# Query items moved to odd steps in one attention layer, queries projected 512 columns at a time in the next

### What is the reference?

```python
def layer0(x):                                   # 8 heads of 64 channels
    n = group_norm(x, gn_w, gn_b)
    q, k, v = split_heads(einsum('dc,bchw->bdhw', qkv_w, n))
    attn = softmax(einsum('bnchw,bncyx->bnhwyx', q, k) / sqrt(C))
    o = einsum('bnhwyx,bncyx->bnchw', attn, v)
    return einsum('dc,bchw->bdhw', out_w, o) + out_b + x
def layer1(x):                                   # one head of 512 channels
    h = group_norm(x, gn_scale, gn_bias)
    q, k, v = conv1x1(h, wq, bq), conv1x1(h, wk, bk), conv1x1(h, wv, bv)
    attn = softmax(einsum('bci,bcj->bij', q, k) * C ** -0.5)
    return x + conv1x1(einsum('bcj,bij->bci', v, attn), wp, bp)
```

### What was edited?

In the first layer `BESIDE` lists what the steps t = 0 to 7 of head pairs 1 to 3 project: a pair (pairs ahead, item). The last two query items of the pair itself, Q + 2 and LATE, move from t = 2 and 4 to t = 1 and 3, and two key items of the next pair move to t = 2 and 4; the last pair has no next one, so it projects in t = 1 and 3 in place of t = 2 and 4. On VectorE, in odd steps, the maxima of head 0 are issued ahead of the reciprocal of head 1 of the step before. In the second layer the queries are projected for 512 positions at a time, in two pieces of two row tiles, each in a whole PSUM slot; that happens after unit 1 and at the end of the image for the next one, instead of after each unit. The query buffers hold 512 columns instead of 256, and one buffer is allocated in another place.

```diff
@@ -560,7 +560,7 @@
 
         FIRST = (K, K + 1, Q, Q + 1, K + 2, K + 3, Q + 2, LATE)
         NEXT = (*KS, Q, Q + 1)
-        BESIDE = (1, K), (1, K + 1), (0, Q + 2), (1, K + 2), (0, LATE), (1, K + 3), (1, Q), (1, Q + 1)
+        BESIDE = (1, K), (0, Q + 2), (1, K + 1), (0, LATE), (1, K + 2), (1, K + 3), (1, Q), (1, Q + 1)
         ITEMS = PAIRS * len(FIRST)
 
         def items_at(s, last):
@@ -1143,10 +1143,12 @@
                 for s in range(LAG, STEPS + LAG):
                     c = s - LAG
                     turn_los(c, 0)
-                    if LAG < s <= STEPS:
+                    if LAG < s <= STEPS and s % 2 == 0:
                         inverses(s - 1, 1)
                     if s < STEPS:
                         maxima(s, 0)
+                    if LAG < s <= STEPS and s % 2 == 1:
+                        inverses(s - 1, 1)
                     turn_los(c, 1)
                     if s < STEPS:
                         inverses(s, 0)
@@ -1247,15 +1249,15 @@
 
         n_his = (n_hi, sb("n1_hi", [P, KT, N], F32R))
         n_los = (n_lo, sb("n1_lo", [P, KT, N], F32R))
-        q_hi = sb("q1_hi", [P, KT, QU], F32R)
-        q_lo = sb("q1_lo", [P, KT, QU], F32R)
+        pt_hi = sb("pt1_hi", [P, JT, QU], F32R)
         x_in = sb("x1_in", [P, 2, N])
         y = sb("y", [P, 2, KT, QU])
         w_g = [w_bc[kt // 2][:, kt % 2] for kt in range(KT)]
         v_hi = sb("v1_hi", [P, JT, C], F32R)
         v_lo = sb("v1_lo", [P, JT, C], F32R)
+        q_hi = sb("q1_hi", [P, KT, HALF], F32R)
+        q_lo = sb("q1_lo", [P, KT, HALF], F32R)
         probs = sb("probs1", [P, PROBS, N])
-        pt_hi = sb("pt1_hi", [P, JT, QU], F32R)
         pt_lo = sb("pt1_lo", [P, JT, QU], F32R)
         dot = sb("key_bias_dot", [P, N])
         key_bias = sb("key_bias", [P, JT])
@@ -1289,21 +1291,22 @@
         mix_added = sem("mix1_added")
         U = UNITS
         MEANS_AT, VARS_AT = 1, 2
+        NEXT_Q_AT = 1
         DOTS = 2 * KT
 
         def order(last):
             items = [("V", 0), ("V", 1)]
             for s in range(U):
                 items += [("S", s, 0), ("S", s, 1)]
-                if s + 1 < U:
-                    items.append(("Q", s + 1))
+                if s == NEXT_Q_AT:
+                    items += [("Q", 1, 0), ("Q", 1, 1)]
                 if s == 0:
                     items += [("V", 2), ("V", 3)]
                 if not last and s in (MEANS_AT, VARS_AT):
                     items.append(("GN", s))
-            return items if last else items + [("Q", U)]
-
-        pre = [("Q", U)]
+            return items if last else items + [("Q", 2, 0), ("Q", 2, 1)]
+
+        pre = [("Q", 2, 0), ("Q", 2, 1)]
         ring = Slots(pre, order(False), ("V", "Q", "S"), ("V", "Q", "GN"))
         ring_last = Slots(pre, order(True), ring.act_kinds, ring.dve_kinds, ring)
 
@@ -1362,19 +1365,21 @@
 
         @block.tensor
         def _(pe):
-            def project_q(u, at, par, ms=range(KT)):
-
-                cols = slice((u % U) * QU, (u % U + 1) * QU)
-                for m in ms:
-                    for kt in range(KT):
-                        rows = slice(m * P, (m + 1) * P)
-                        mm = three(nc, slot[:, at, m * QU:(m + 1) * QU], w_g[kt][:, 0, rows], w_g[kt][:, 1, rows],
-                                   n_his[par][:, kt, cols], n_los[par][:, kt, cols], kt == 0, kt == KT - 1)
+            def project_q(half, m, at, par):
+
+                cols = slice(half % 2 * HALF, (half % 2 + 1) * HALF)
+                rows = slice(m * P, (m + 1) * P)
+                for kt in range(KT):
+                    mm = three(nc, slot[:, at, m % 2 * HALF:(m % 2 + 1) * HALF], w_g[kt][:, 0, rows], w_g[kt][:, 1, rows],
+                               n_his[par][:, kt, cols], n_los[par][:, kt, cols], kt == 0, kt == KT - 1)
                 return mm
 
             pe.wait_ge(norm.lo_done, B * KT + KT)
             pe.wait_ge(g_loaded, 32)
-            project_q(U, 0, 0).then_inc(slot_full, 1)
+            for m in range(KT):
+                mm = project_q(2, m, m // 2, 0)
+                if m % 2 == 1:
+                    mm.then_inc(slot_full, 1)
             for kt in range(KT):
                 pe.wait_ge(m_loaded[kt], 16)
 
@@ -1412,10 +1417,10 @@
                     if t == 0 and half == 0 and u == 0:
                         pe.wait_ge(act_released, r.act_before(b))
                         pe.wait_ge(dve_released, r.dve_before(b))
-                    elif t == 0 and half == 0:
-                        pe.wait_ge(act_released, r.act_done(b, ("Q", u)))
-                        pe.wait_ge(dve_released, r.dve_done(b, ("Q", u)))
-                    qs = slice(t * P, (t + 1) * P)
+                    elif t == 0 and half == 0 and u == NEXT_Q_AT + 1:
+                        pe.wait_ge(act_released, r.act_done(b, ("Q", 1, 1)))
+                        pe.wait_ge(dve_released, r.dve_done(b, ("Q", 1, 1)))
+                    qs = slice((u % 2 * TILES + t) * P, (u % 2 * TILES + t + 1) * P)
                     cols = slice(half * HALF, (half + 1) * HALF)
                     for kt in range(KT):
                         mm = three(nc, slot[:, r.slot(("S", u, t)), cols], q_hi[:, kt, qs], q_lo[:, kt, qs],
@@ -1460,9 +1465,14 @@
                         if s >= 1:
                             turn_item(s - 1, a)
                         scores(s, a // 2, a % 2)
-                    if s + 1 < U:
-                        r.wait_free(pe, act_released, dve_released, b, ("Q", s + 1))
-                        project_q(s + 1, r.slot(("Q", s + 1)), par).then_inc(slot_full, 1)
+                    if s == NEXT_Q_AT:
+                        for m in range(KT):
+                            piece = ("Q", 1, m // 2)
+                            if m % 2 == 0:
+                                r.wait_free(pe, act_released, dve_released, b, piece)
+                            mm = project_q(1, m, r.slot(piece), par)
+                            if m % 2 == 1:
+                                mm.then_inc(slot_full, 1)
                     if s == 0:
                         project_v(2)
                         project_v(3)
@@ -1473,13 +1483,15 @@
                     if s >= 1:
                         mixes(s - 1)
                 if not last:
-                    r.wait_free(pe, act_released, dve_released, b, ("Q", U))
                     pe.wait_ge(norm.lo_done, b * KT + (B * KT + 2 * KT))
                 for a in range(TURNS):
                     turn_item(U - 1, a)
                     if not last:
-                        mm = project_q(U, r.slot(("Q", U)), 1 - par, [a])
-                        if a == KT - 1:
+                        piece = ("Q", 2, a // 2)
+                        if a % 2 == 0:
+                            r.wait_free(pe, act_released, dve_released, b, piece)
+                        mm = project_q(2, a, r.slot(piece), 1 - par)
+                        if a % 2 == 1:
                             mm.then_inc(slot_full, 1)
                 mixes(U - 1)
 
@@ -1487,14 +1499,15 @@
 
         @block.scalar
         def _(act):
-            def q_his(at):
-                for m in range(KT):
-                    done = nc.scalar.activation(q_hi[:, m], slot[:, at, m * QU:(m + 1) * QU], ACT.Identity,
+            def q_his(piece, at):
+                for m in (2 * piece, 2 * piece + 1):
+                    done = nc.scalar.activation(q_hi[:, m], slot[:, at, m % 2 * HALF:(m % 2 + 1) * HALF], ACT.Identity,
                                                 bias=turned[:, T_KBQ, m:m + 1])
                 done.then_inc(act_released, 1)
 
-            act.wait_ge(slot_full, 1)
-            q_his(0)
+            for piece in range(2):
+                act.wait_ge(slot_full, piece + 1)
+                q_his(piece, piece)
 
             def body(b, par, last):
                 r = ring_last if last else ring
@@ -1536,9 +1549,10 @@
                         next_norm(2)
                         next_norm(3)
                     exponentials(s, 1)
-                    if s + 1 < U:
-                        act.wait_ge(slot_full, r.full(b, ("Q", s + 1)))
-                        q_his(r.slot(("Q", s + 1)))
+                    if s == NEXT_Q_AT:
+                        for piece in range(2):
+                            act.wait_ge(slot_full, r.full(b, ("Q", 1, piece)))
+                            q_his(piece, r.slot(("Q", 1, piece)))
                     if s == 0:
                         v_his(2)
                         v_his(3)
@@ -1548,17 +1562,18 @@
                 for a in range(TURNS):
                     turn_his(U - 1, a)
                 if not last:
-                    act.wait_ge(slot_full, r.full(b, ("Q", U)))
-                    q_his(r.slot(("Q", U)))
+                    for piece in range(2):
+                        act.wait_ge(slot_full, r.full(b, ("Q", 2, piece)))
+                        q_his(piece, r.slot(("Q", 2, piece)))
 
             over_pairs(act, body)
 
```

(23 more changed lines are left out.)

### What did one profiled run look like?

One profiled execution on the slowest core, in us unless ns is written; L12 is line 12 of the kernel. 1 busy time (PEld: TensorE's weight loads), 2 busy tenths in 40 slices (PEclk: granted clock), 3 DMA queues, 4 the chain that ended last, 5 costly groups with the idle time before them and its releaser, 6 DMA issues. The chain is left out here.

```text
span 3421.9 us, 59026 instructions
## 1 busy us (share of the span) xinstructions
PE 3364.7 (98%) x22656; PEld 3043.3 (89%) x22656; DVE 2063.2 (60%) x3485; ACT 1838.3 (54%) x3537; POOL 1098.6 (32%) x1044
## 2 busy tenths in 40 slices
PE   8999999999999999999999999999999999999999
PEld 5998898898898898899889889889999999989998
DVE  3786687587488488578668758743443434434333
ACT  2787588488488488578668748822222222222221
POOL 2345245245245334434524524512021120202200
PEclk9999999999999999999999999999999999999999
DMA  9343433433532533524343343231121211112101
GB/s 346 93 105 99 133 93 97 142 84 89 161 87 75 154 94 86 160 77 108 102 126 100 91 147 81 70 134 56 56 75 38 74 50 62 64 48 75 50 25 38
DMA packets 203191, 329.08 MB, mean 96 GB/s; under 512 B 23584, under 2 KB 154784, under 8 KB 200864
## 3 DMA queue, kind: packets, MB, share of 16 engines
q1 hardware_dynamic: 202912, 325.30, 32.3%
HBM read 178.41 MB, written 46.14 MB: 66 GB/s over the span
## 5 line engine op out<-in xcount | busy, mean ns | idle before, releaser
L1186 POOL TENSOR_SCALAR probs<-probs,inverse 128x1024 f32<-128x1024 f32 x512 | 576.3, 1126 | 1103.5 <-DVE inverse L1101 1103.5
L1105 DVE TENSOR_TENSOR pt_lo<-turn,pt_hi 128x512 fp32r<-128x512 f32 x1024 | 700.8, 685 | 97.0 <-ACT pt_hi L1000 76.7
L1000 ACT ACTIVATE pt_hi<-turn 128x512 fp32r<-128x512 f32 x1024 | 611.5, 597 | 147.5 <-PE turn L858 128.3
L992 ACT ACTIVATE probs<-slot,neg_max 128x1024 f32<-128x1024 f32 x512 | 569.8, 1113 | 206.6 <-DVE neg_max L1095 206.6
L858 PE MATMUL turn<-tables,probs 128*128 128x128 f32 x4096 | 618.0, 273 | 27.8 <-POOL probs L1186 18.4
L1095 DVE TENSOR_REDUCE neg_max<-slot 128x1 f32<-128x1024 f32 x512 | 619.2, 1211 | 1.2
L858 PEld LDWEIGHTS turn<-tables,probs 128*128 128x128 f32 x4096 | 487.4, 141 | 114.2 <-POOL probs L1186 25.2
L874 PE MATMUL mix<-pt_hi,vt 128*128 128x256 f32 x2048 | 494.2, 322 | 0.9 <-DVE stage L1075 0.2
L874 PE MATMUL mix<-pt_lo,vt 128*128 128x256 f32 x2048 | 410.5, 281 | 0.0
L1698 POOL TENSOR_SCALAR probs<-probs,inverse 128x1024 f32<-128x1024 f32 x64 | 71.9, 1124 | 915.8 <-DVE inverse L1617 915.8
L874 PEld LDWEIGHTS mix<-pt_lo,vt 128*128 128x128 f32 x2048 | 315.2, 189 | 0.0
(11 more groups left out here) (160 smaller groups left out, 6767.0 us busy)
## 6 DMA issues: line engine op xcount, KB each, us to landing
q_both<-stage SPq DMA_DIRECT2D x496, 128.0 KB, 2.4
x_in<-x SPq DMA_DIRECT2D x88, 512.0 KB, 4.3
w_b<-w_split_dram SPq DMA_DIRECT2D x64, 512.0 KB, 4.2
w_a<-w_split_dram SPq DMA_DIRECT2D x64, 512.0 KB, 4.8
k_both<-stage SPq DMA_DIRECT2D x256, 64.0 KB, 2.0
x_in<-x SPq DMA_DIRECT2D x64, 256.0 KB, 4.0
probs<-x SPq DMA_DIRECT2D x32, 512.0 KB, 4.0
x<-probs SPq DMA_DIRECT2D x32, 512.0 KB, 5.5
```

The costliest lines, as they stand in the source:

```text
L992: nc.scalar.activation(probs[:, k, :], slot[:, r.slot(("S", i, e)), :], ACT.Exp, bias=neg_max[:, k:k + 1], accum_out=total[:, k:k + 1]).th ...
L1000: nc.scalar.activation(pt_hi[:, a], turn[:, a % 2], ACT.Copy).then_inc(turn_hi, 1)
L1105: nc.vector.tensor_tensor(pt_lo[:, a], turn[:, a % 2], f(pt_hi[:, a]), ALU.subtract).then_inc(turn_lo, 1)
L1186: nc.gpsimd.tensor_scalar(probs[:, k, :], probs[:, k, :], inverse[:, k:k + 1], 1.0, ALU.mult, ALU.mult).then_inc(probs_ready, 1)
```

### How long did it take before?

| what | before |
|---|---|
| median of 3 runs | 3424.42 us (3422.54 to 3425.76) |
| profiled execution, its own time | 3424.2 us |
| span of its trace | 3421.9 us |
| PE (TensorE matmul) busy | 3364.7 us, 98% |
| PEld (weight load) busy | 3043.3 us, 89% |
| DVE (VectorE) busy | 2063.2 us, 60% |
| ACT (ScalarE) busy | 1838.3 us, 54% |
| POOL (GpSimd) busy | 1098.6 us, 32% |

### What was expected?

TensorE was taken to bound both layers, so only fewer or shorter matmuls or its gaps could move the end. 3424.4 - 7.7 (second layer) - 6 (first layer) = 3410.7 us, predicted as 3411 us, range 3402 to 3419.

### Did it help?

Change in run time: -0.45%.

The changed kernel takes 3409.04 us (median of 6 runs, 3408.26 to 3413.54) against 3424.36 us before: 15.3 us less, a ratio of 0.9955 with a 95% interval of 0.9945 to 0.9965.

What follows compares the result with a forecast made beforehand.

Steps and rivals of the forecast that it cites:

- 6 us in the first layer: First layer: gain taken between 3.6 us (all handed back) and 16.4 us (none), nearer the lower end.
- 7.7 us in the second: Second layer: 96 wide matmuls replace 192 narrow ones for queries, saving 0.96 us per image, 7.7 us for eight.
- fill the gaps: First layer, last head pair: query projections moved into odd steps should close sixteen gaps for GpSimd's probabilities, 16.4 us.
- the maxima going first: First layer, odd steps: maxima issued earlier shorten the chain feeding the next step; no separate size given.
- TensorE loses only 16.4 us: Most of the first layer: TensorE's only listed loss is 16.4 us to GpSimd, the sum of sixteen odd gaps.
- what the even steps hand back: First layer: two even steps losing a projection may wait about 0.8 us each, 12.8 us in all.
- no new stall: Second layer: evictions keep their elements and new slot waits fall behind 5.5 us pieces, so no added wait.
- The way to the other side: First layer: even steps wait 2 us each, 32 us against 16.4 recovered, ending about 3432 us; slower given 0.04.

### Why was the prediction right, and where a step of it was wrong?

**The main cause.** The change took the kernel from 3424.36 to 3409.04 us. The larger part is VectorE's order in the first layer: with the maxima ahead of the other head's reciprocal in odd steps and nothing else changed, the kernel took 3413.09 us, 10.8 us less. The second layer's change alone took it to 3419.86 us, 4.0 us less. The moved projections are worth 4.1 us alone (3419.78 us), and nothing once the order is new: with them put back and all else changed, the kernel took 3408.94 us. The 95% intervals of these single gains reach 3 to 4 us either way; what separates the causes is the distances between starts below, which repeat in every image.

**The time and its sum.** Forecast were 3411 us (3402 to 3419), from 6 us in the first layer and 7.7 us in the second. The time is 2 us under the forecast, but the terms are off in opposite ways, so that this closeness is in part luck: the traces show 9.8 us between the first and the last step of the first layer (7.1 us of it in the four steps of each image that the change was aimed at), and in the second layer 0.56 us per image, about 4.5 us for eight.

**First layer: the gain was put down to the wrong edit.** The forecast said that the late query projections, moved into the odd steps of the last head pair, fill the gaps in which TensorE waited there for GpSimd's probabilities (1.03 and 1.02 us at the end of steps 25 and 27, of 32 in an image), and that the maxima going first would help. The gaps did close. They are also larger than the rows say: a projection is 12 matmuls of 0.120 us, 1.44 us, yet step 25 without one took 6.96 us and step 26 with one 7.00, so as an estimate 1.40 us of step 25 was waiting. And the forecast's reading that TensorE loses only 16.4 us, to GpSimd, in most of the first layer passes over 7.9 us for VectorE's low half in the same list of waits. The main point is another: the steps without a projection were bound by a chain through VectorE and ScalarE, in which the maxima of one head's scores stood behind a reciprocal that waited 0.41 us for the other head's exponentials. With only the order changed, the maxima start 0.56 us sooner, and the odd step takes 6.40 us instead of 6.96. A projection in that step only fills it: with only the places changed, the odd steps take 7.01 us.

**First layer: what the even steps hand back.** The forecast let the two even steps that lose their projection hand back up to 0.8 us each, by waiting for VectorE's low half as step 24 does. That is what happened: step 26 ends in a gap of 0.82 us and takes 6.83 us instead of 7.00, and step 28 ends in 0.57 us and takes 6.25 instead of 7.00. This is also why moving the projections adds nothing to the new order: two shortened odd steps and two full even ones take 26.76 us, two full odd ones and two partly shortened even ones 27.01 us.

**Second layer: the step that failed is "no new stall".** The forecast was that half as many matmuls, each twice as wide, project the queries without a new wait. The halved number pays a little more than forecast. The changed kernel's projections start 0.227 us apart and not 0.230, which was read from the score matmuls, so that 192 x 0.120 us becomes 96 x 0.227 us: 1.25 us per image instead of 0.96. But the mix of unit 1 now waits in its third part, in seven of eight images. Before, 48 projecting matmuls of 0.120 us followed unit 2's scores, 5.8 us, in which the other engines finished the probabilities of unit 2's second tile. The coefficients of the next image's norm came after that, once the mix had begun, as they still do. These are rows of the kernel before: the first matmul of the projection, GpSimd's normalisation of the probabilities, the norm's variances, the first matmul of the mix, GpSimd's power for the norm, and the first sum:

```profile
2781.33 0.28 PE L482 MATMUL slot<-n_hi,w_b 128*128 128x256 f32 x1
...
2784.84 1.12 POOL L1698 TENSOR_SCALAR probs<-probs,inverse 128x1024 f32<-128x1024 f32 x1 [5.29 <-DVE inverse L1617]
...
2787.09 0.28 PE L437 MATMUL slot<-norm_var,tables 128*128 128x4 f32 x2
2787.22 0.36 PE L482 MATMUL mix<-pt_hi,v_hi 128*128 128x256 f32 x1
...
2790.70 1.02 POOL L444 TENSOR_TENSOR norm_rstd<-norm_var_eps,tables 128x4 f32<-128x4 f32 x1 [4.73 <-DVE norm_var_eps L440]
...
2792.23 0.48 DVE L1630 SCALAR_TENSOR_TENSOR y<-mix,b,y 128x256 f32<-128x256 f32 x1
```

The normalisation is over 1.26 us before the mix starts (2784.84 + 1.12 and 2787.22), and nothing stands ahead of the power. The first sum starts 5.01 us after the mix. In the changed kernel the block is gone, and the mix starts at 2775.60 while the maxima and exponentials of unit 2's second tile are still to come. The normalisation then runs from 2778.97 to 2780.09, behind the start of the mix, and holds up the power, whose input was there at 2778.82. VectorE waits 2.28 us for that power, and the first sum starts 5.99 us after the mix. The four parts of a mix share two buffers, so the third waits for that sum: its first matmul starts 0.80 us after the one before it instead of 0.12, a loss of 0.68 us in seven of eight images, 4.8 us. Per image 1.25 - 0.68 is 0.57 us, and 0.56 were measured. With the power issued ahead of the normalisation, the 0.80 us fell to 0.38, and images came 0.42 us sooner after one another (143.55 us instead of 143.97).

**The way to the other side.** Named as the strongest way to a slower kernel was that even steps of the first layer without a projection wait 2 us each. They wait 0.82 and 0.57 us, both times for a low half; the normalisation came in time.

### What carries over to other kernels?

A gap in front of a bound engine can be filled with work from elsewhere or removed by shortening the chain that makes it; here the second was an exchange of two lines, and the first, on top of it, was worth nothing. On an engine that takes its instructions in order, look for a short one that waits for another engine (0.16 us of work, 0.41 us of waiting) ahead of the long one that the chain needs. And when a block of matmuls is removed or moved, list what the other engines finished behind it: the block here covered 5.8 us in which the probabilities of a tile were finished, and without it their normalisation stood in the way of the next image's norm. That took 0.68 of the 1.25 us that were gained per image.

### What did the runs show of the hardware?

A small VectorE product of 128 x 4 elements, with both inputs in SBUF, took 0.89 us instead of 0.16 us while GpSimd ran a normalisation of 128 x 1024 elements in SBUF, and ended with it to within 0.01 us, in seven of seven images. The Trainium skill says in "SBUF — State Buffer", section "Who interferes with whom", that a VectorE instruction with two SBUF inputs contends with a GpSimd instruction that reads SBUF, and that such contention is an exclusive lock. The trace agrees with it in this product. The product just ahead, also with two SBUF inputs, started 0.04 us after the row of the normalisation and still took 0.16 us; why it was not held is not shown.

With the clock granted at 0.997 over the span, matmuls of 256 columns start 0.120 us apart and those of 512 columns 0.227 us, 13 ns less than two of 256. The Trainium skill gives in "TensorE: Matmul & The Clock Gate", section "Back-to-back issue gap", N/2.4 + 2.5 ns for an isolated gap, which as an estimate is 109 and 216 ns, and would have made the fewer matmuls of the second layer worth 0.24 us per image. The traces show larger distances in both sizes, and the measured ones, which make it 1.25 us per image, decide.
